# VectorE turns a step's odd projection before it inverts the odd pair's sums

## The chip, the cores and the metric

The kernel runs on one core of a Trainium2 chip. The metric is the device time of one execution in microseconds. The kernel before took 1743.75 us, the median of three runs (1740.67, 1743.75 and 1743.85).

## The reference

The input is x of shape (32, 256, 128) in fp32. Two layers follow each other, each added to its own input after a layer norm:

- `x = x + layernorm(attention(layernorm(x)))`. The attention has 16 heads of 64, runs over 256 positions of each of the 32 rows of the batch, turns q and k by rotary sine and cosine, masks causally, takes the softmax of the scores and weighs v, and projects 1024 features back to 128.
- `x = x + layernorm(block(layernorm(x)))`, where the block is a second attention (16 heads of 8, over the 32 rows at each position) and a mixture of 8 experts with the best 2 of each token.

The change lies in the first layer only. What is computed of it there:

```python
proj = x @ W_in.T + b_in                      # q, k, v: 3 * 1024 features
q, k = _rope(q, sin, cos), _rope(k, sin, cos)
att = softmax(where(mask, q @ k.T / 8, -inf))
y = (att @ v) @ W_out.T + b_out
```

## The kernel before, in words

`attention_part` works through the 32 rows of the batch one after the other, and `second_part` through the second layer afterwards. A row b has 256 positions (two tiles of 128) and eight pairs of heads, u = 0 to 7. Each engine has an order of its own, written out by hand in a function `step(b)`, and the engines meet only by semaphores. `step(b)` handles one row in four steps, s = 0 to 3. Each step deals with two pairs of heads, the even one (2s) and the odd one (2s+1), and at the same time with two projections, n = 2s and n = 2s+1, of the next row. The stages of a pair are spread over the steps, so that several rows and pairs are in flight:

- **TensorE** (L657 on) does, in this order in each step: the transposes of the probabilities of pair 2s (`turn_probs`, L641), the scores of the two pairs two ahead, 2s+2 and 2s+3 (`score`, L630, 16 matmuls for both), the products with the values of pairs 2s-1 and 2s (`weigh_values`, L653), the even projection of q of the next row (`project_qk`, L593, 6 matmuls), a side job, the transposes of pair 2s+1, the odd projection, of k, and another side job. The eight side jobs of a row share one bank, `side_p`: v2 and v3 in step 0 (parts of the value projection, L616), out0 in step 1 (output projection, L603), out1 and xT in step 2 (xT are the transposes of the normed input of the row two ahead, L609), v0 and v1 in step 3 (L616). v0 follows xT in the bank, so it waits until ScalarE and VectorE have taken xT out of it.
- **VectorE** (L528 on) does in each step: the maxima of the two pairs two ahead (`maxima`, L488, four reductions for each pair, each an instruction and a read of its accumulator), in step 3 the low half of x (`low_half_x`, L465, which reads xT's result), the inverse of the even pair's sums (`invert_sums`, L496), the turn of the even projection (`turn`, L477: two instructions that add the bias and multiply by cosine and sine), some of the layer norms' work (L519 and L525 in step 0, L459 in step 1, the output's bias L503 in steps 1 and 2, L509 and L513 in step 3), the inverse of the odd pair's sums, and the turn of the odd projection; in step 0 the statistics of the row two ahead follow (L446, L450).
- **ScalarE** takes the exponentials of the scores (L370, with their sums), copies the transposed probabilities (L357) and the heads (L363) out of PSUM, and copies v (L350) and the high half of x (L393).
- **GpSimd** weighs the probabilities of a pair by the inverse of its sums (`weigh`, L301 and L304) and adds the two parts of a turned projection into q or k (`add_turned`, L294), one of each by turns. The weighing waits for the inverse. The addition waits for the swap.
- **SP** issues the swap of halves of each turned projection (`swap_halves`, L258, four DMAs for each), and loads and stores x. Its swap n waits for the turn n.

The waits that matter around the change: `turn(row, n)` waits until TensorE has made projection n (`qk_ready`), until the swap of projection n-4 has landed and until GpSimd's addition of n-4 is done (`rotated`). `invert_sums(row, u)` waits until ScalarE has taken the exponentials of pair u (`exp_done`). `project_qk(row, n)` waits for the turn of n-1, because both projections use the one bank `qk_p`. `maxima(row, u)` waits for the scores. The exponentials wait for the maxima, `turn_probs` waits for the weighing, for the copy of the transposed probabilities of the pair before and for the copied heads.

In VectorE's step the pair u = 2s+2 is the one whose scores are taken in that step: its inverse is used by GpSimd at once, and its transposes come a step later on TensorE.

Of the kernel before, what the change touches and what calls it, by code (L numbers as in the profile page):

```python
# [78 lines left out]
def wait(engine, semaphore, value):  # L79

    if isinstance(value, int) and value <= 0:
        return
    engine.wait_ge(semaphore, value)
# [9 lines left out]
def attention_part(nc, x, w_qkv, w_out, bias_qk, bias_v, bias_out, turns, identity, masks, x1, second):  # L93
# [5 lines left out]
    with ctx:  # L99
# [100 lines left out]
        def unit(b, u, ahead):  # L200
            return b + (u + ahead) // PAIRS, (u + ahead) % PAIRS
# [224 lines left out]
        def _(dve):  # L426
# [3 lines left out]
            def split_low(part):  # L430
                of = slice(part * FEATS, (part + 1) * FEATS)
                dve.wait_ge(w_hi, part + 1)
                dve.tensor_tensor(w_hl[:, LO, of], wqkv_sb[:, of], w_hl[:, HI, of].bitcast(F32), ALU.subtract).then_inc(w_lo, 1)

            def wait_tables():
                dve.wait_ge(const_loaded, 16 * 4)

            def add_out_bias():
                dve.wait_ge(bv_product, 1)
                dve.tensor_tensor(bsum_sb[:, :], turned_p[0:1, 0:D], bout_sb[:, :], ALU.add).then_inc(bsum_made, 1)  # L440

            def normalise(row):
                dve.wait_ge(x_loaded[row.parity], row.count_of_parity(16, 16))
                xs = x_in[row.parity]
                for t in range(TILES):
                    last = dve.bn_stats(stat_in[:, t, :], xs[:, t, :])  # L446
                last.then_inc(ln_stat, 1)
                wait(dve, ln_stat, row.count(1, 1))
                for t in range(TILES):
                    last = dve.bn_aggr(mv_in[:, t, :], stat_in[:, t, :])  # L450
                last.then_inc(ln_step, 1)

            def normalise_end(row):
                xs = x_in[row.parity]
                dve.wait_ge(ln_root, row.count(2, 2))

                wait(dve, xT_ready, row.count(1, 0))
                for t in range(TILES):
                    last = dve.tensor_scalar(x_norm[:, t, :], xs[:, t, :], mv_in[:, t, 0:1], rstd_in[:, t:t + 1],  # L459
                                             ALU.subtract, ALU.mult)  # L460
                    last.then_inc(ln_step, 1)

            def low_half_x(row):
                dve.wait_ge(x_hi, row.count(1, 1))
                dve.tensor_tensor(x_hl[row.parity][:, LO, :], side_p[:, 0:COLS],  # L465
                                  x_hl[row.parity][:, HI, :].bitcast(F32), ALU.subtract).then_inc(x_lo, 1)

            def turn(row, n):

                j, side = divmod(n, 2)  # L470
                dve.wait_ge(qk_ready, row.count(8, n + 1))
                wait(dve, swapped[n % 4], row.count(2 * 64, 64 * (n // 4)))
                wait(dve, rotated, row.count(8, n - 3))
                for c in range(2):
                    col = side * PAIRS + 2 * j + c
                    part = qk_p[:, c * COLS:(c + 1) * COLS].unsqueeze(1).to_broadcast([128, 2, COLS])
                    last = dve.scalar_tensor_tensor(out=turned_ab[n % 4][:, :, c, :], in0=part, scalar=bqk_sb[:, col:col + 1],  # L477
                                                    in1=turn_sb[:, side, :, :], op0=ALU.add, op1=ALU.mult)
                last.then_inc(turned, 1)

            def maxima(row, u):

                dve.wait_ge(scores_ready, row.count(PAIRS, u + 1))
                wait(dve, exp_done, row.count(PAIRS, u - 3))
                for h in range(2):
                    for t, at, keys in BLOCKS:
                        s = scores[u % 2][:, h, at:at + keys]
                        last = dve.tensor_tensor_reduce(s, s, mask_sb[:, COLS - keys:COLS], -1.0, 3.0e38, ALU.add, ALU.min,  # L488
                                                        neg_max[u % 4][:, t, h:h + 1])
                    last.then_inc(max_done, 1)  # L490

            def invert_sums(row, u):

                dve.wait_ge(exp_done, row.count(PAIRS, u + 1))
                wait(dve, weighed, row.count(PAIRS, u - 3))
                dve.reciprocal(inv[u % 4][:, :, :], sums[u % 4][:, :, :]).then_inc(inv_done, 1)  # L496

            def add_bias(row, t):

                if t == 0:  # L500
                    wait(dve, out_step, (row + -1).count(6, 6))
                dve.wait_ge(out_ready, row.count(2, t + 1))
                dve.tensor_tensor(att[:, t, :], side_p[:, 0:D], ball_sb[:, t, :], ALU.add).then_inc(out_step, 1)  # L503

            def finish(row):

                dve.wait_ge(out_step, row.count(6, 2))
                for t in range(TILES):
                    last = dve.bn_stats(stat_out[:, t, :], att[:, t, :])  # L509
                last.then_inc(out_step, 1)  # L510
                wait(dve, out_step, row.count(6, 3))
                for t in range(TILES):
                    last = dve.bn_aggr(mv_out[:, t, :], stat_out[:, t, :])  # L513
                last.then_inc(out_step, 1)

            def finish_end(row):
                dve.wait_ge(out_root, row.count(2, 2))
                for t in range(TILES):
                    last = dve.tensor_scalar(att[:, t, :], att[:, t, :], mv_out[:, t, 0:1], rstd_out[:, t:t + 1],  # L519
                                             ALU.subtract, ALU.mult)  # L520
                last.then_inc(out_step, 1)
                dve.wait_ge(out_step, row.count(6, 5))
                dve.wait_ge(res_loaded[row.parity], row.count_of_parity(16, 16))
                wait(dve, x_stored[row.parity], row.count_of_parity(16, 0))
                dve.tensor_tensor(x_new[row.parity][:, :, :], att[:, :, :], x_res[row.parity][:, :, :],  # L525
                                  ALU.add).then_inc(out_step, 1)

            def step(b):  # L528
                nxt, prev, old, new = b + 1, b + -1, b + -2, b + 2
                if b.static and b.number() == -1:  # L530
                    dve.wait_ge(first_loaded, 16 * 2)
                    for part in range(2):
                        split_low(part)
                if b.static and b.number() == 0:
                    dve.wait_ge(const_act, 2)
                for s in range(STEPS):
                    row, u = unit(b, 2 * s, 2)
                    if row.exists():
                        maxima(row, u)
                        maxima(row, u + 1)  # L540
                    if s == 3 and new.exists():
                        low_half_x(new)
                    if row.exists():
                        invert_sums(row, u)
                    if nxt.exists():
                        turn(nxt, 2 * s)
                    if s == 0 and old.exists():
                        finish_end(old)
                    if s == 1 and new.exists():
                        normalise_end(new)  # L550
                    if s in (1, 2) and prev.exists():
                        add_bias(prev, s - 1)
                    if s == 3 and prev.exists():
                        finish(prev)
                    if row.exists():
                        invert_sums(row, u + 1)
                    if nxt.exists():
                        turn(nxt, 2 * s + 1)
                    if s == 0 and b.static and b.number() == -1:
                        split_low(2)  # L560
                        wait_tables()
                    if s == 0 and new.exists():
                        normalise(new)
                if b.static and b.number() == -1:
                    add_out_bias()

            for number in range(-2, ROWS + 2):
                step(Row(0, number))
# [793 lines left out]
```

## Time and profile before

| what | value |
|---|---|
| median of three runs | 1743.75 us (1740.67 to 1743.85) |
| the profiled execution's own time | 1744.95 us |
| its span | 1742.9 us |
| TensorE, matmuls busy | 1620.4 us (93%) |
| TensorE, weight loads busy | 1370.9 us (79%) |
| VectorE busy | 1424.3 us (82%) |
| ScalarE busy | 1197.1 us (69%) |
| GpSimd busy | 941.8 us (54%) |
| mean share of the DMA queue of SP | 21.6% |

The span is cut by the profile into 40 slices with the busy share of each engine in tenths. The attention part fills the first 24 of them, about 1050 us:

```profile
PE   5999999999999999999999994699999999999997
PEld 4788888888888888888888873588788888888886
DVE  5888888888888888888888864778878888888884
ACT  3878777787787787787877872466566666666652
POOL 2767676777776676766767762323333334333322
PEclk9999999999999999999999997899999999999998
```

PE is TensorE's matmuls, PEld its weight loads, DVE VectorE, ACT ScalarE and POOL GpSimd. PEclk is the granted clock of TensorE in tenths. In the timelines below each row has the start in us, the length in us, the engine, the line of the kernel, the operation, what it writes and reads, and the number of instructions that are merged in it; in brackets stands how long the engine was idle before it and who ended that. Matmuls are pipelined and their ends overlap the next start, so steps are measured from start to start.

### The profile page before, as it was taken

The page shows a single profiled execution, that of the slowest core. Times are in us where ns is not written, and L with a number is a line of the kernel's source. Part 1 is how long each engine was busy: PE and PEld are TensorE (multiplying, and loading weights), DVE is VectorE, ACT ScalarE, POOL GpSimd, SP SyncE. Part 2 cuts the span into 40 slices and gives each one's busy share as a digit, 9 for nine tenths or more (in the row PEclk, how much of TensorE's full clock was granted, in tenths as well). Part 3 has the DMA queues.
Part 4 walks back from the last instruction along what each step waited for, and adds up shares of the span by engine and source line. Part 5 has one row for each costly group of instructions (what it writes and reads, how often), then busy time and mean ns, then how long its engine had stood idle before and what let it go on. Part 6 is the DMA issues. An engine that isn't in the chain of part 4 may idle for free. (4 is left out here: it accounts for less than half of the span.)

```text
span 1742.9 us, 47413 instructions
## 1 busy us (share of the span) xinstructions
PE 1620.4 (93%) x14578; PEld 1370.9 (79%) x14578; DVE 1424.3 (82%) x4938; ACT 1197.1 (69%) x3427; POOL 941.8 (54%) x1256
## 2 busy tenths in 40 slices
PE   5999999999999999999999994699999999999997
PEld 4788888888888888888888873588788888888886
DVE  5888888888888888888888864778878888888884
ACT  3878777787787787787877872466566666666652
POOL 2767676777776676766767762323333334333322
PEclk9999999999999999999999997899999999999998
DMA  5233323333333333332232321000001000000000
GB/s 187 74 77 82 81 74 83 77 75 83 76 81 78 76 81 79 75 84 76 75 83 75 79 59 30 13 1 20 20 24 32 18 18 18 18 18 18 22 23 12
DMA packets 104503, 99.15 MB, mean 57 GB/s; under 512 B 20689, under 2 KB 70610, under 8 KB 104146
## 3 DMA queue, kind: packets, MB, share of 16 engines
q1 hardware_dynamic: 103536, 96.72, 21.6%
q10 hardware_dynamic: 866, 1.26, 0.2%
q8 instruction: 41, 0.67, 0.2%
q14 instruction: 60, 0.49, 0.1%
HBM read 22.41 MB, written 8.39 MB: 18 GB/s over the span
## 5 line engine op out<-in xcount | busy, mean ns | idle before, releaser
L370 ACT ACTIVATE probs<-scores,neg_max 128x256 f32<-128x256 f32 (+1 forms) x1024 | 423.2, 429 | 100.9 <-DVE neg_max L488 98.0
L477 DVE SCALAR_TENSOR_TENSOR turned_ab<-qk_p,bqk_sb,turn_sb 128x512 f32<-128x512 f32 x512 | 358.7, 742 | 13.5 <-PE qk_p L593 12.2
L294 POOL TENSOR_TENSOR qk<-turned_ab,swapped_b 128x512 f32<-128x512 f32 x256 | 328.9, 1285 | 65.7 <-DMA swapped_b<-turned_ab 52.9
L488 DVE CUSTOM_DVE_ANT_0 scores<-scores,mask_sb 128x256 f32<-128x256 f32 (+1 forms) x1024 | 327.3, 390 | 5.3 <-PE scores L630 5.3
L301 POOL TENSOR_TENSOR probs<-probs,inv 128x256 f32<-128x256 f32 x256 | 157.4, 615 | 269.1 <-DVE inv L496 268.9
L1218 PEld LDWEIGHTS down<-w_sb,mid 128*128 128x128 f32 x2048 | 247.1, 192 | 30.3 <-DVE acc L1065 14.4
L593 PE MATMUL qk_p<-x_hl,w_hl 128*128 128x256 f32 x1536 | 252.4, 301 | 15.8 <-DVE turned_ab L477 10.3
L1218 PE MATMUL down<-w_sb,mid 128*128 128x128 f32 x2048 | 253.0, 277 | 8.7 <-DVE acc L1065 6.1
L357 ACT ACTIVATE probs_T<-turned_p 128x768 f32<-128x768 f32 x256 | 208.2, 813 | 76.9 <-PE turned_p L641 72.3
L304 POOL TENSOR_SCALAR probs<-probs,inv 128x256 f32<-128x256 f32 x512 | 240.2, 483 | 0.0
L593 PEld LDWEIGHTS qk_p<-x_hl,w_hl 128*128 128x128 f32 x1536 | 200.8, 192 | 47.8 <-issue 23.3
L969 ACT ACTIVATE mid<-up 128x512 f32<-128x512 f32 x256 | 147.9, 607 | 122.6 <-PE up L1209 117.9
L641 PE MATMUL turned_p<-ident,probs 128*128 128x128 f32 x1536 | 211.4, 274 | 12.7 <-issue 9.6
L370 ACT ACTIVATION_READ_ACCUMULATOR probs<-scores,neg_max 128x1 f32 x1024 | 219.6, 214 | 0.0
L1065 DVE SCALAR_TENSOR_TENSOR acc<-down,gates,acc 128x128 f32<-128x128 f32 x512 | 142.9, 341 | 83.8 <-PE down L1218 82.2
L641 PEld LDWEIGHTS turned_p<-ident,probs 128*128 128x128 f32 x1536 | 175.9, 141 | 43.7 <-issue 26.2
L630 PE MATMUL scores<-qk 64*128 64x256 f32 (+1 forms) x2048 | 203.4, 338 | 0.0
L653 PE MATMUL turned_p<-probs_T,v_sb 128*64 128x256 f32 (+1 forms) x2048 | 194.9, 332 | 1.8 <-ACT probs_T L357 1.8
L630 PEld LDWEIGHTS scores<-qk 64*128 64x128 f32 x2048 | 167.2, 188 | 33.3 <-ACT probs L370 10.7
L653 PEld LDWEIGHTS turned_p<-probs_T,v_sb 128*64 128x64 f32 x2048 | 126.7, 136 | 54.6 <-ACT probs_T L357 2.3
L496 DVE RECIPROCAL inv<-sums 128x4 f32<-128x4 f32 x256 | 44.9, 175 | 130.8 <-ACT probs L370 130.8
L488 DVE DVE_READ_ACCUMULATOR2_ANT neg_max<- 128x1 f32 x1024 | 141.8, 139 | 0.0
(116 smaller groups left out, 2617.1 us busy)
## 6 DMA issues: line engine op xcount, KB each, us to landing
swapped_b<-turned_ab SPq DMA_DIRECT2D x1024, 64.0 KB, 2.0
x_in<-in_x SPq DMA_DIRECT2D x32, 128.0 KB, 2.2
x_res<-in_x SPq DMA_DIRECT2D x32, 128.0 KB, 2.3
x<-x_new SPq DMA_DIRECT2D x32, 128.0 KB, 1.9
xb<-x SPq DMA_DIRECT2D x16, 256.0 KB, 2.8
xr<-x SPq DMA_DIRECT2D x16, 256.0 KB, 3.0
out<-fin SPq DMA_DIRECT2D x64, 64.0 KB, 1.7
w_sb<-in_w SPq DMA_DIRECT2D x2, 1024.0 KB, 8.8
```

The lines of the kernel that those rows point to most:

```text
L294: pool.tensor_tensor(qk[row.parity][:, side, 2 * j:2 * j + 2, :], turned_ab[n % 4][:, 0, :, :], swapped_b[n % 4][:, :, :], ALU.add).then_i ...
L301: pool.tensor_tensor(p[:, :, COLS:KEYS], p[:, :, COLS:KEYS], i[:, 1, :].unsqueeze(2).to_broadcast([128, 2, 128]), ALU.mult)
L304: last = pool.tensor_scalar(p[:, h, 0:COLS], p[:, h, 0:COLS], i[:, 0, h:h + 1], 1.0, ALU.mult, ALU.mult)
L357: act.activation(probs_T[u % 2][:, :], turned_p[:, 0:2 * KEYS], ACT.Copy).then_inc(probsT_copied, 1)
L370: last = act.activation(probs[u % 4][:, h, at:at + keys], scores[u % 2][:, h, at:at + keys], ACT.Exp, scale=-1.0, bias=neg_max[u % 4][:, t ...
L477: last = dve.scalar_tensor_tensor(out=turned_ab[n % 4][:, :, c, :], in0=part, scalar=bqk_sb[:, col:col + 1], in1=turn_sb[:, side, :, :], o ...
L488: last = dve.tensor_tensor_reduce(s, s, mask_sb[:, COLS - keys:COLS], -1.0, 3.0e38, ALU.add, ALU.min, neg_max[u % 4][:, t, h:h + 1])
L593: last = pe.matmul(qk_p[:, c * COLS:(c + 1) * COLS], w_hl[:, of_w, at:at + 128], x_hl[row.parity][:, of_x, :], start=c == 0 and i == 0, st ...
L630: last = pe.matmul(scores[u % 2][:, h, at:at + keys], q[of, first:first + 128], k[of, 0:keys], start=True, stop=True)
L641: last = pe.transpose(turned_p[:, h * KEYS + to:h * KEYS + to + 128], probs[u % 4][:, h, of:of + 128], ident[:, :])
L653: last = pe.matmul(heads_p[u % 2][64 * h:64 * h + 64, first:COLS], v[:, t, f:f + HEAD_DIM], p[:, at:at + COLS - first], start=t == 0, stop ...
L1218: last = pe.matmul(down[e % 2][:, t * D:(t + 1) * D], mid[e % 2][:, half, 128 * t:128 * t + 128], w2_sb[:, e, half, :], start=half == 0, s ...
```

## The change

In VectorE's `step(b)` the turn of the odd projection is issued before the inverse of the odd pair's sums. Both functions are the same as before, and so is everything else of the step and of the other engines.

```diff
@@ -552,10 +552,10 @@
                         add_bias(prev, s - 1)
                     if s == 3 and prev.exists():
                         finish(prev)
+                    if nxt.exists():
+                        turn(nxt, 2 * s + 1)
                     if row.exists():
                         invert_sums(row, u + 1)
-                    if nxt.exists():
-                        turn(nxt, 2 * s + 1)
                     if s == 0 and b.static and b.number() == -1:
                         split_low(2)
                         wait_tables()
```

## Rows read from the trace of the kernel before

**Rows 1.** Busy us of each engine (instructions), attention part; TensorE's clock, DMA share.

```profile
60.00:1060.00 1000.00, 967.29 (x8407) 812.55 (x8406) 839.01 (x3209) 782.41 (x2765) 690.46 (x994) 1.00 0.30 77
```

**Rows 2.** Who waited for whom: us in total, times, longest.

```profile
DVE inv L496 <- ACT probs L370: 130.8, 98, 2.0
...
PE side_p L616 <- DVE x_hl L465: 12.7, 30, 0.8
```

**Rows 3.** Timeline, TensorE, step 3 of a row, then step 0.

```profile
508.16 1.58 PE L630 MATMUL scores<-qk 64*128 64x256 f32 x16
...
511.12 0.97 PE L593 MATMUL qk_p<-x_hl,w_hl 128*128 128x256 f32 x6
512.50 0.96 PE L616 MATMUL side_p<-w_hl,x_hl 128*128 128x512 f32 x3 [0.42 <-DVE x_hl L465]
...
513.88 0.97 PE L593 MATMUL qk_p<-x_hl,w_hl 128*128 128x256 f32 x6
...
516.15 1.58 PE L630 MATMUL scores<-qk 64*128 64x256 f32 x16
...
519.11 0.96 PE L593 MATMUL qk_p<-x_hl,w_hl 128*128 128x256 f32 x6
519.91 0.86 PE L616 MATMUL side_p<-w_hl,x_hl 128*128 128x512 f32 x3
...
521.58 0.97 PE L593 MATMUL qk_p<-x_hl,w_hl 128*128 128x256 f32 x6
...
523.83 1.58 PE L630 MATMUL scores<-qk 64*128 64x256 f32 x16
```

**Rows 4.** Timeline, end of step 2 and step 3: odd projection, then VectorE.

```profile
506.19 0.96 PE L593 MATMUL qk_p<-x_hl,w_hl 128*128 128x256 f32 x6
...
508.12 0.18 DVE L496 RECIPROCAL inv<-sums 128x4 f32<-128x4 f32 x1 [2.01 <-ACT probs L370]
508.23 1.41 DVE L477 SCALAR_TENSOR_TENSOR turned_ab<-qk_p,bqk_sb,turn_sb 128x512 f32<-128x512 f32 x2
509.55 0.42 DVE L488 CUSTOM_DVE_ANT_0 scores<-scores,mask_sb 128x256 f32<-128x256 f32 x1
...
512.03 0.42 DVE L465 TENSOR_TENSOR x_hl<-side_p,x_hl 128x256 fp32r<-128x256 f32 x1
...
512.45 1.37 DVE L477 SCALAR_TENSOR_TENSOR turned_ab<-qk_p,bqk_sb,turn_sb 128x512 f32<-128x512 f32 x2
```

**Rows 5.** Timeline, first row of the loop: VectorE idle until the scores are there.

```profile
40.09 1.58 PE L630 MATMUL scores<-qk 64*128 64x256 f32 x16
...
41.17 0.43 DVE L488 CUSTOM_DVE_ANT_0 scores<-scores,mask_sb 128x256 f32<-128x256 f32 x1 [2.96 <-PE scores L630]
```

**Rows 6.** Timeline, TensorE, a step 3 with no low half to take.

```profile
1018.55 1.58 PE L630 MATMUL scores<-qk 64*128 64x256 f32 x16
...
1026.29 1.58 PE L630 MATMUL scores<-qk 64*128 64x256 f32 x16
```

**Rows 7.** Timeline, steps 0 and 1: the odd inverse, GpSimd behind it, who uses it.

```profile
523.51 0.17 DVE L496 RECIPROCAL inv<-sums 128x4 f32<-128x4 f32 x1
...
523.76 0.61 POOL L301 TENSOR_TENSOR probs<-probs,inv 128x256 f32<-128x256 f32 x1 [0.97 <-DVE inv L496]
...
525.59 1.28 POOL L294 TENSOR_TENSOR qk<-turned_ab,swapped_b 128x512 f32<-128x512 f32 x1 [0.29 <-PE scores L630]
...
527.92 0.67 ACT L363 ACTIVATE heads_T<-turned_p 128x256 f32<-128x256 f32 x2
...
528.33 0.61 POOL L301 TENSOR_TENSOR probs<-probs,inv 128x256 f32<-128x256 f32 x1 [1.47 <-DVE inv L496]
...
529.39 0.82 PE L641 MATMUL turned_p<-ident,probs 128*128 128x128 f32 x6
...
531.15 0.85 PE L641 MATMUL turned_p<-ident,probs 128*128 128x128 f32 x6 [0.24 <-issue]
```

**Rows 8.** VectorE's scaling of the attention output: shortest, median and longest in ns.

```profile
L519 DVE TENSOR_SCALAR att<-att,mv_out,rstd_out x64: 316/378/1481, 106.9 to 1060.8; 128x128 f32<-128x128 f32 x64
```

## The prediction

> **What bounds the kernel now.** I read the page's busy shares first, then the busy times of the attention part, then who waited for whom, and last the timeline of one row of the loop, engine by engine. The page shows TensorE busiest over the whole span. In the attention part it is busy 967 of 1000 us, at a granted clock of 1.00, while VectorE, ScalarE and GpSimd have between 160 and 310 us to spare [rows 1]. So the end is set by TensorE's queue, and an edit on VectorE is worth only what TensorE waits for VectorE. The reader should look for such waits. There is one that comes back in every row: the value projection v0 waits for VectorE's low half of x, 30 times, 12.7 us in all, about 0.42 us each [rows 2]. VectorE's own list has the other half of the story: the inverse of the sums waited for ScalarE's exponentials 98 times, 130.8 us [rows 2], and an engine that works in order holds everything behind such a wait.
>
> One row of the loop has four steps. Step 3 begins with the scores at 508.16, step 0 of the next row at 516.15, step 1 at 523.83 [rows 3]. Steps 3 and 0 give TensorE the same work (two pairs of scores, two products with the values, two projections of q or k, two value projections, two sets of transposes), yet step 3 takes 516.15 - 508.16 = 7.99 us and step 0 takes 523.83 - 516.15 = 7.68 us. The difference, 0.31 us, lies between the two projections: even to odd is 513.88 - 511.12 = 2.76 us in step 3 and 521.58 - 519.11 = 2.47 us in step 0 [rows 3]. The 0.42 us wait of v0 stands in that stretch of step 3.
>
> **The change part by part.** Nothing is added or removed. In each step the inverse of the odd pair's sums (one instruction, 0.18 us) and the odd projection's turn (two instructions, 1.41 us) change places [rows 4]. The semaphores waited for are the same, only the order is new.
>
> First, the turn. In step 2 the odd projection runs from 506.19 for 0.96 us and so is there at 507.15, but VectorE stands at the inverse until 508.12, idle for 2.01 us, and starts the turn at 508.23 [rows 4]. With the new order the turn starts when the projection is there: step 0 shows a projection from 519.11 for 0.96 us, even turn soon behind it and done before the next projection at 521.58, so I take 507.2. It is then over at about 508.6, and the inverse follows, 0.5 us later than now.
>
> Second, what was queued behind the turn: the maxima of the next step. In step 3 they start at 509.55, that is 1.39 us after the scores begin, when the turn lets them [rows 3, 4]. With the turn and the inverse over at 508.7 they would wait for the scores themselves. The nearest row for that is one in the first row of the loop, where VectorE sat idle for the scores: scores from 40.09, first maximum at 41.17, so 1.08 us [rows 5]. New start: 508.16 + 1.08 = 509.24, which is 0.31 us earlier. The bounds of this term are 0 (the maxima don't move) and 0.79 us on the side of gain (half of the 1.58 us of scores, that is one pair, with nothing for the way to VectorE: 509.55 - 508.95 = 0.60 us). I take 0.31, from the row that shows the wait itself.
>
> Third, the low half and TensorE. The eight maxima take 512.03 - 509.55 = 2.48 us, the low half 0.42 us, and v0 starts at 512.50 [rows 3, 4]. All shift by 0.31, so v0 starts at 512.19, with 0.42 - 0.31 = about 0.1 us of wait left. By that alone the step would be 7.99 - 0.31 = 7.68 us. Then the next bound: the odd projection needs the even turn, which needs the even projection. In step 0 that chain (2.47 us from projection to projection) is what TensorE keeps to. In step 3 the even projection ends at 511.12 + 0.97 = 512.09 and the even turn starts at 512.45 now, and could start at about 512.14. So step 3 can't come below 2.47 us there: the saving is at most 2.76 - 2.47 = 0.29 us. The two answers (0.31 and 0.29) agree, and I take 0.30. A step in the last row with nothing to split shows it too: with no low half at all, scores from 1018.55 to 1026.29 are 7.74 us, although the maxima are not earlier there [rows 6].
>
> The other three steps. In steps 1 and 2 v0 has no counterpart that waits for VectorE, and step 0 keeps to the chain just named, so their maxima may start 0.3 us earlier and TensorE gains nothing.
>
> Fourth, what gets later: the inverse of the odd pair, and GpSimd's weighing behind it. The worst place is step 0, where VectorE has long work ahead of both and both are ready: the inverse moves from 523.51 by a whole pair of turns less the overlap, about 1.3 us (at most 1.41, the pair's time) [rows 7]. GpSimd's weighing then starts at 525.1 in place of 523.76. The addition behind it at 525.59 takes up 0.29 us of idle time and the next weighing at 528.33 has 1.47 us of it: 1.76 us against 1.3, so that weighing stays where it is [rows 7]. TensorE wants the late pair's weights at 529.39, and they would be ready at 525.1 + (525.59 - 0.29 - 523.76) = 526.6: a margin of 2.8 us. So I cost the late inverse at nothing. It is hidden by a pair's weights being made a whole step ahead. If that cover were gone, each row would lose up to 1.3 us. SP's queue sees the odd swaps earlier or at the same time and in the same order, no later. The next swaps also wait for GpSimd's addition of four projections before, two steps away, which moves by 1.0 us at most; I cost that at nothing too.
>
> Here a rule is worth weighing. One instruction of VectorE, that scales the attention output just ahead of the pair in question, takes between 316 and 1481 ns for the same form [rows 8]. The Trainium skill (SBUF — State Buffer, "SBUF: two separate sides") says that VectorE and GpSimd share one pair of ports as an exclusive lock: an instruction of one that reads two tensors of SBUF, or runs in a two-port mode, shuts the other out until it is over. By it the spread in that row is a collision, and moving GpSimd's work could make a new one. The work that moves (the weighing from 523.8 to 525.1 and the addition behind it) comes to lie beside statistics and maxima, which read one tensor of SBUF, so by the rule nothing is lost here; if the collision did come, it is the third rival.
>
> **The sum.** 30 waits at 0.42 us are 12.7 us; 0.12 us of each remains (0.42 - 0.30), so 12.7 - 30 x 0.12 = 9.1 us. I take 9.0 us. The profiled execution took 1744.95 us with a span of 1742.9, so it would take 1735.9. It lies 1.2 us above the median 1743.75, from which I forecast 1743.75 - 9.0 = **1734.8 us**, 0.52% faster.
>
> **The rivals.**
> (a) The wait of v0 goes altogether and the chain of the even turn gives way as well: 12.7 us saved, 1731.0. For it: the list of waits puts the whole 12.7 us down to the low half [rows 2]. Against: step 0, which has no such wait, still takes 2.47 us [rows 3].
> (b) Half the shift: the first maximum after a full set of scores comes later than 1.08 us, or the turn in step 2 starts late. 4.5 us saved, 1739.2. For it: rows 5 is a single row from the first row of the loop.
> (c) No change, 1743.8. It would be so if the maxima don't start earlier, or if earlier work on VectorE is paid back by the lock: the scaling in step 0 held for 1.48 - 0.32 = 1.16 us more. The copy of the heads at 527.92 + 0.67 = 528.59, fed by these maxima, is wanted by the transposes at 529.39, a margin of 0.8 us; the rest, 0.36 us in 30 rows, is 10.8 us lost against 9.0 gained, 1745.5. Against it: neither GpSimd's addition beside that instruction nor the inverse that starts it is moved.
> (d) Slower: the late inverse reaches TensorE. The place is step 1, GpSimd's weighing from 528.33, wanted by the transposes at 531.15 [rows 7]. It ends at about 529.87, so it has 1.28 us of margin on top of GpSimd's 1.76: it decides from an inverse that is late by 3.0 us, against the 1.3 worked out. Were there no margin, it would cost 1.3 us in 30 rows, 39 us, less 9: 1774. For it: GpSimd starts both weighings, at 523.76 and at 528.33, out of an idle wait for an inverse [rows 7], so it does follow every delay of one. Against: the delay needed is more than twice the one that the order brings.
>
> **Numbers.** Forecast 0.74, (a) 0.08, (b) 0.07, (c) 0.07, (d) 0.04. No change can be told from one below 0.2% (3.5 us). Faster by more: 0.74 + 0.08 and most of (b), 0.87; within: 0.09; slower: 0.04. The range is 1731.0 to 1739.5: from rival (a) to rival (b), which leaves (c) and (d) and a little of the edges outside. It also holds the spread of the three runs before, 3.2 us.
>
> **What would show it.** In the changed kernel the idle time of the inverse behind ScalarE should nearly vanish from VectorE's waits, and idle time ahead of the turns and of the maxima appear in its place. The first maximum of step 3 should come 1.08 us after the scores begin, v0's wait be 0.1 us, step 3 last 7.69 us, and the other three steps what they last now. GpSimd's weighing in step 0 should start 1.3 us later with no new wait of TensorE. The forecast is wrong if step 3 stays at 7.99 (rivals b and c), or if steps 0 to 2 grow (d).

## The result

The changed kernel takes 1733.89 us, the median of four runs (1732.80 to 1735.87), where the kernel before took 1743.8 us (four runs, 1740.67 to 1744.10) beside it. The ratio is 0.9948, with a 95% interval of 0.9931 to 0.9966. That is 9.9 us or 0.5% less; forecast were 1734.8 us and 9.0 us less. Run again later on another occasion, it took 1732.43 us against 1743.8 us, a ratio of 0.9938 (0.9924 to 0.9951).

The profiled execution of the changed kernel took 1735.87 us, with a span of 1732.9 us: 10.0 us less than the span before. First the busy times of the attention part (columns as in [rows 1]) and the list of waits (as in [rows 2]):

```profile
60.00:1060.00 1000.00, 970.15 (x8406) 812.69 (x8404) 850.23 (x3223) 786.22 (x2766) 689.14 (x1001) 1.00 0.31 77
```

```profile
DVE turned_ab L477 <- PE qk_p L593: 76.7, 135, 1.8
...
DVE scores L488 <- PE scores L630: 48.9, 96, 3.0
...
PEld side_p L616 <- DVE x_hl L465: 6.2, 30, 0.2
...
DVE inv L496 <- ACT probs L370: 5.7, 3, 2.0
```

VectorE's idle time has changed its cause. Before, the inverse waited 130.8 us for ScalarE with everything queued behind it [rows 2]. Now it waits 5.7 us, and VectorE's idle time stands ahead of the turns (76.7 us) and of the maxima (48.9 us), where nothing that is ready is held up. v0's wait for the low half has left the list of the matmuls; what is left of it is 0.2 us each on the weight loads.

The same two steps as in [rows 3], from the timeline of TensorE and the weight load of v0. Step 3 of a row begins at 503.56, step 0 at 511.25 and step 1 at 518.95:

```profile
503.56 1.58 PE L630 MATMUL scores<-qk 64*128 64x256 f32 x16
...
506.52 0.98 PE L593 MATMUL qk_p<-x_hl,w_hl 128*128 128x256 f32 x6
507.49 0.96 PE L616 MATMUL side_p<-w_hl,x_hl 128*128 128x512 f32 x3
...
509.00 0.97 PE L593 MATMUL qk_p<-x_hl,w_hl 128*128 128x256 f32 x6
...
511.25 1.58 PE L630 MATMUL scores<-qk 64*128 64x256 f32 x16
...
516.70 0.77 PEld L593 LDWEIGHTS qk_p<-x_hl,w_hl 128*128 128x128 f32 x6 [0.39 <-DVE turned_ab L477]
516.70 0.97 PE L593 MATMUL qk_p<-x_hl,w_hl 128*128 128x256 f32 x6 [0.15 <-DVE turned_ab L477]
...
518.95 1.58 PE L630 MATMUL scores<-qk 64*128 64x256 f32 x16
```

And VectorE at the end of step 2 and in step 3, as in [rows 4]:

```profile
502.59 1.41 DVE L477 SCALAR_TENSOR_TENSOR turned_ab<-qk_p,bqk_sb,turn_sb 128x512 f32<-128x512 f32 x2 [1.08 <-PE qk_p L593]
503.91 0.17 DVE L496 RECIPROCAL inv<-sums 128x4 f32<-128x4 f32 x1
504.53 0.43 DVE L488 CUSTOM_DVE_ANT_0 scores<-scores,mask_sb 128x256 f32<-128x256 f32 x1 [0.45 <-PE scores L630]
...
507.02 0.42 DVE L465 TENSOR_TENSOR x_hl<-side_p,x_hl 128x256 fp32r<-128x256 f32 x1
...
507.53 1.41 DVE L477 SCALAR_TENSOR_TENSOR turned_ab<-qk_p,bqk_sb,turn_sb 128x512 f32<-128x512 f32 x2
```

Step 3 now takes 511.25 - 503.56 = 7.69 us, as step 0 does (7.70 here). It took 7.99 us. The maxima start 0.97 us after the scores begin, in place of 1.39 us, and VectorE is idle for 0.45 us ahead of them: they wait for the scores and no longer for the turn. Over the loop, steps 0 to 2 are what they were (7.7, 8.1 and 8.1 us).

Where the 10.0 us of span came from, by the starts of the scores of step 3 in the second row of the loop and thirty rows later: 61.88 and 1018.55 before, 61.47 and 1008.81 after. The stretch between them is 956.67 us before and 947.34 us after, 9.33 us less. That is the gain of the loop. The 0.41 us ahead of it and the 0.26 us behind it are no larger than what separates two executions of one kernel: when the changed kernel was run again, the same scores started at 61.84. Of the 9.33 us, 29 rows give 0.30 us each, about 8.7 us, and the first row 0.16 us. Most of the rest, 0.34 us, is one step 3 of 8.33 us before, whose scores start at 603.79. There the odd turn starts 0.28 us late behind the inverse (603.75 for 0.18 us), and the profile names nobody for it:

```profile
604.21 1.41 DVE L477 SCALAR_TENSOR_TENSOR turned_ab<-qk_p,bqk_sb,turn_sb 128x512 f32<-128x512 f32 x2 [0.28 <-issue]
```

This is no accident of one execution. Two of the kernels below, which keep the old order in step 2, have the same idle time and a long step in the same row (8.33 and 8.29 us), and no kernel in which that turn is issued earlier has such a step 3.

### The profile page after: what moved, and what is told of

Same layout as the page of the kernel before. It is cut to its first block and busy times, and to the rows that moved or that the text cites. A ratio compares the mean times of both kernels' runs of the same rounds, so it can differ in the third digit from the quotient of the medians.

```text
span 1732.9 us, 47413 instructions
## 1 busy us (share of the span) xinstructions
PE 1623.4 (94%) x14578; PEld 1371.4 (79%) x14578; DVE 1431.2 (83%) x4938; ACT 1200.7 (69%) x3427; POOL 936.5 (54%) x1256
## 5 line engine op out<-in xcount | busy, mean ns | idle before, releaser
L477 DVE SCALAR_TENSOR_TENSOR turned_ab<-qk_p,bqk_sb,turn_sb 128x512 f32<-128x512 f32 x512 | 360.2, 745 | 77.1 <-PE qk_p L593 76.7
L488 DVE CUSTOM_DVE_ANT_0 scores<-scores,mask_sb 128x256 f32<-128x256 f32 (+1 forms) x1024 | 328.7, 394 | 49.1 <-PE scores L630 48.9
L593 PE MATMUL qk_p<-x_hl,w_hl 128*128 128x256 f32 x1536 | 252.1, 300 | 16.4 <-DVE turned_ab L477 9.6
L593 PEld LDWEIGHTS qk_p<-x_hl,w_hl 128*128 128x128 f32 x1536 | 200.5, 191 | 51.7 <-issue 23.1
L653 PE MATMUL turned_p<-probs_T,v_sb 128*64 128x256 f32 (+1 forms) x2048 | 194.9, 332 | 1.8 <-ACT probs_T L357 1.8
L653 PEld LDWEIGHTS turned_p<-probs_T,v_sb 128*64 128x64 f32 x2048 | 126.7, 136 | 54.6 <-ACT probs_T L357 2.3
L488 DVE DVE_READ_ACCUMULATOR2_ANT neg_max<- 128x1 f32 x1024 | 145.5, 142 | 0.0
L603 PE MATMUL side_p<-wout_sb,heads_T 128*128 128x128 f32 x1024 | 124.9, 275 | 1.0 <-ACT heads_T L363 0.6
```

The lines of the kernel that those rows point to most:

```text
L593: last = pe.matmul(qk_p[:, c * COLS:(c + 1) * COLS], w_hl[:, of_w, at:at + 128], x_hl[row.parity][:, of_x, :], start=c == 0 and i == 0, st ...
L653: last = pe.matmul(heads_p[u % 2][64 * h:64 * h + 64, first:COLS], v[:, t, f:f + HEAD_DIM], p[:, at:at + COLS - first], start=t == 0, stop ...
```

## Experiments

The times of the runs below are medians of the runs of each kernel. The comparison is always with the kernel before on the same chip, which took 1744.28 us beside the first four, 1743.04 us beside the next three, 1743.8 us beside three more and 1742.9 us beside the last two. In kernels with lines added, the line numbers stand one to three higher.

**Step 2 alone.** The old order everywhere but in step 2.

```diff
+                    if nxt.exists() and (s == 2):
+                        turn(nxt, 2 * s + 1)
                     if row.exists():
                         invert_sums(row, u + 1)
-                    if nxt.exists():
+                    if nxt.exists() and not (s == 2):
                         turn(nxt, 2 * s + 1)
```

> The kernel before, with the two changed places swapped in step 2 of each row alone. My theory: the whole gain comes from the maxima of step 3, which stand behind the odd turn of step 2; step 3 falls from 7.99 to 7.69 us, the other steps stay at 7.68, 8.10 and 8.10, and the time is 1734.5 us (within 1.5 of the changed kernel). Rival: the gain is spread over the steps (each odd turn freed a bit of TensorE), and one step in four brings about a quarter, 1741.3 us.

Measured: 1732.19 us, ratio 0.9934 (0.9921 to 0.9948). In the timeline of TensorE the steps from 503.68 on are 7.70, 7.68, 8.10 and 8.10 us. The whole gain is there, from one of the four swaps in a row.

**All but step 2.** The same edit with the two conditions exchanged.

> The kernel before, with the places swapped in steps 0, 1 and 3, and the old order in step 2. My theory: no gain in the loop, step 3 stays at 7.99 us, and the late inverses (1.2 us in step 0) cost nothing; 1743.5 us, with at most 0.5 us off at the start of the loop. Rival of the spread gain: about 1736 us. Rival of the late inverse, that the late inverses cost something which the gain of step 2 hid: above 1746 us.

Measured: 1743.29 us, ratio 0.9998 (0.9989 to 1.0007). Step 3 stays at 7.99 us. Three of the four swaps neither gain nor lose anything that the whole time shows; the thirty rows take 956.12 us against 956.67. The two runs together show the place: the odd turn of step 2, ahead of the maxima of step 3. They also show that the late inverses of the other steps cost nothing.

**The low half of x alone, earlier.** The kernel before, with the low half between the maxima of the two pairs.

```diff
                     if row.exists():
                         maxima(row, u)
-                        maxima(row, u + 1)
                     if s == 3 and new.exists():
                         low_half_x(new)
+                    if row.exists():
+                        maxima(row, u + 1)
```

> The kernel before, with the low half of x in step 3 taken between the maxima of the two pairs, 1.2 us earlier; the odd inverse and turn keep the old order. It takes v0's wait away and leaves the even turn where it is. Theory A, that v0's wait is what costs (so my sum: 30 waits of 0.42 us): the wait goes, step 3 falls to about 7.7 us, 1735 us. Theory B, that step 3 is as much bound by VectorE's list down to the even turn (maxima, low half, inverse, turn, 513.82 us) on which the odd projection waits (513.88): v0's wait goes from the list of waits, a wait of the odd projection for the turn of some 0.4 us comes in its place, step 3 stays at 7.99 us and the time at 1743.8 us.

Measured: 1741.24 us, ratio 0.9989 (0.9980 to 0.9998). The timeline of its step 3, which begins at 507.31, first TensorE and then the even turn on VectorE:

```profile
507.31 1.58 PE L631 MATMUL scores<-qk 64*128 64x256 f32 x16
...
511.08 0.86 PE L617 MATMUL side_p<-w_hl,x_hl 128*128 128x512 f32 x3
511.88 0.85 PE L642 MATMUL turned_p<-ident,probs 128*128 128x128 f32 x6
513.00 0.98 PE L594 MATMUL qk_p<-x_hl,w_hl 128*128 128x256 f32 x6 [0.27 <-DVE turned_ab L477]
...
515.25 0.92 PE L631 MATMUL scores<-qk 64*128 64x256 f32 x8
...
511.56 1.38 DVE L477 SCALAR_TENSOR_TENSOR turned_ab<-qk_p,bqk_sb,turn_sb 128x512 f32<-128x512 f32 x2
```

v0 starts 3.77 us into the step with no wait; before it started after 4.34 us with a wait of 0.42. But the step takes 515.25 - 507.31 = 7.94 us, only 0.05 less, for now the odd projection waits for the even turn. That turn starts 4.25 us into the step, against 512.45 - 508.16 = 4.29 us before [rows 3, 4]. Theory B holds in the main; the wait that came is 0.27 us on the matmuls in place of some 0.4, and the time did not stay quite where it was, as the interval lies just under 1 (the steps account for 1.5 us). The wait that the profile named, 30 times 0.42 us, was worth next to nothing by itself: behind it stood a second path, through the same VectorE list to the even turn, that ended at nearly the same time. The counterpart, with the even turn earlier and v0's wait left as it is, was not run.

**The same edit in the changed kernel.**

> The changed kernel, with the low half of x between the maxima of the two pairs. It takes away the rest of v0's wait. My theory: the chain even projection, even turn, odd projection (2.47 us) is what binds step 3 now, so step 3 stays at 7.69 us and the time at 1733.9 us. Rival: v0's remaining 0.1 us still counts; step 3 falls to 7.6 us and the time to 1731 us.

Measured: 1733.87 us, ratio 0.9941 (0.9928 to 0.9955), step 3 at 7.69 us. The odd projection waits for the even turn here (0.16 us on the matmuls). The even turn starts 1.02 us after the even projection here (507.81 against 506.79), as it does in step 0 of the changed kernel (515.23 against 514.21), so it waits for the projection and not for VectorE's list. So the changed kernel's step 3 is bound by the chain even projection, even turn, odd projection, and v0's rest of a wait is covered.

**The inverse put off.** In the changed kernel, the odd inverse of step 0 is taken out and issued in step 1, behind the maxima of the first pair.

```diff
                     if row.exists():
                         maxima(row, u)
+                    if b.exists() and s == 1:
+                        invert_sums(b, 3)
+                    if row.exists():
                         maxima(row, u + 1)
...
-                    if row.exists():
+                    if row.exists() and s != 0:
                         invert_sums(row, u + 1)
```

> The changed kernel, with the odd inverse of step 0 alone put off to step 1, behind the maxima of the first of its two pairs: some 2.0 us later than in the changed kernel, 3.2 us later than in the kernel before. My theory, that a late inverse has a margin in GpSimd's idle time (0.47 us before the next weighing) and in the time to TensorE's transposes (1.4 us), 1.9 us together: nothing or a tenth of a us per row, 1734 to 1738 us. Rival, that a late inverse costs from the first tenth of a us: 2.0 us a row, 1795 us.

Measured: 1734.65 us, ratio 0.9952 (0.9939 to 0.9966). Counted from the start of step 1, the inverse stood at 523.51 - 523.83 = -0.32 us in the kernel before [rows 3, 7]; here it starts at +2.76 us (522.83, with the scores at 520.07), so 3.08 us later. Step 1 grows from 8.10 to 8.13 us in this row, and takes between 8.09 and 8.23 us in the others.

**The inverse put off further,** behind the maxima of both pairs of step 1: as above, with the call behind `maxima(row, u + 1)`.

> The changed kernel, with the odd inverse of step 0 put off to step 1 behind the maxima of both its pairs: some 3.2 us later than in the changed kernel. My theory: past the margin of 1.9 us the delay reaches TensorE one for one, step 1 grows by about 1.4 us in each of 31 rows, 1774 to 1780 us, with a wait of the transposes for GpSimd in the trace. Rival without a margin: 3.2 us a row, 1833 us. Rival that TensorE has other slack to take it up: under 1740 us.

Measured: 1775.42 us, ratio 1.0179 (1.0161 to 1.0197). Step 1 of a row, TensorE first, then the start of GpSimd's weighing of the late pair and of the next one:

```profile
538.82 1.58 PE L632 MATMUL scores<-qk 64*128 64x256 f32 x16
...
544.68 0.64 PEld L643 LDWEIGHTS turned_p<-ident,probs 128*128 128x128 f32 x6 [0.33 <-POOL probs L304]
...
547.40 0.87 PE L643 MATMUL turned_p<-ident,probs 128*128 128x128 f32 x6 [1.15 <-POOL probs L304]
548.21 1.58 PE L632 MATMUL scores<-qk 64*128 64x256 f32 x16
...
543.10 0.61 POOL L301 TENSOR_TENSOR probs<-probs,inv 128x256 f32<-128x256 f32 x1 [5.43 <-DVE inv L496]
...
545.82 0.61 POOL L301 TENSOR_TENSOR probs<-probs,inv 128x256 f32<-128x256 f32 x1
```

The inverse starts at 542.85, 4.03 us into the step and 4.35 us later than in the kernel before. The prediction put the margin at 1.76 us of GpSimd's idle time and 1.28 us to the transposes, 3.04 us together. So 1.31 us should be left over; step 1 takes 548.21 - 538.82 = 9.39 us, which is 1.29 more than 8.10. The wait shows where it was placed, at the transposes of the even pair (547.40), with GpSimd working from 543.10 on without a pause. The late pair's own transposes, at 544.68, waited too, by 0.33 us on the weight loads: their larger margin had run out as well. Rival (d) is real, and decides from the point that was worked out for it; the change stays 1.9 us under it.

**The even projection earlier.** What still binds steps 0 and 3 is the even turn's chain, so the projection that starts it is moved between the two products, in all steps. From the changed kernel, on TensorE:

```diff
                     if before.exists():
                         weigh_values(before, m)
-                    if b.exists():
-                        weigh_values(b, 2 * s)
...
                     if nxt.exists():
                         project_qk(nxt, 2 * s)
+                    if b.exists():
+                        weigh_values(b, 2 * s)
```

> The changed kernel, with TensorE's even projection between the two products with the values, not behind both: it is made 0.7 us earlier. My theory: what still binds steps 0 and 3 is the chain even projection, even turn, odd projection, in which TensorE waits about 0.15 us; the turn can start earlier by up to 0.3 us in step 0 and by 0.1 us in step 3, so steps 0 and 3 fall to 7.55 and 7.6 us and the time by 6 to 8 us, to about 1727 us. Rival: the second product comes 0.75 us later, the heads are copied later, and the odd pair's transposes wait for that copy, so nothing is gained or some us are lost: 1734 to 1745 us.

Measured: 1748.69 us, ratio 1.0035 (1.0021 to 1.0048). The wait for the turn is gone and steps 0 and 3 fall to 7.62 us, less than expected, but steps 1 and 2 grow from 8.10 to 8.44 us. Neither theory had that. The matmuls of L593, L603 and L616 fill the whole array (128*128), those of the products L653 half of its columns (128*64), those of the scores half of its rows (64*128). In this order the shape changes twice more than before. That these changes are what costs is a theory at this point; the runs below test it. No wait comes in its place: the late copy of the heads, the rival's mechanism, doesn't show.

**The same in steps 0 and 3 alone.**

> The changed kernel, with TensorE's even projection between the two products with the values in steps 0 and 3 alone. The run that had it in all steps lost 0.34 us in each of steps 1 and 2 and gained 0.07 us in each of steps 0 and 3, where the wait for the even turn went. My theory: both are additive by steps; steps 0 and 3 take 7.62 us, steps 1 and 2 8.10 us, a row 31.44 in place of 31.57 us, and the time is 4 us under the changed kernel, about 1729.5 us. Rival: the steps hang together (the loss moves to other steps), 1734 us or more.

Measured: 1731.45 us, ratio 0.9925 (0.9911 to 0.9938). Steps 3 and 0 take 7.63 us, steps 1 and 2 8.09 and 8.10, a row 31.45 us. By steps it is as expected. The whole time is only 1.0 us under the changed kernel run beside it (1732.43), where the steps give 30 x 0.12 = 3.6 us; the loop does end 3.6 us sooner (the scores of the same step at 1005.20 and 1008.83), and the rest of the span, which the edit does not touch, was 725.9 against 722.0 us in these two executions, whose granted clocks were 0.982 and 0.985.

**The even projection first.** It stands ahead of both products, in steps 0 and 3:

```diff
+                    early = b.exists() and s in (0, 3)
+                    if nxt.exists() and early:
+                        project_qk(nxt, 2 * s)
                     if before.exists():
                         weigh_values(before, m)
                     if b.exists():
                         weigh_values(b, 2 * s)
...
-                    if nxt.exists():
+                    if nxt.exists() and not early:
                         project_qk(nxt, 2 * s)
```

> The changed kernel, with TensorE's even projection ahead of both products with the values in steps 0 and 3. My theory of the loss in steps 1 and 2 of the run before: each change of the tile shape between neighbouring matmuls (128 columns of the array to 64 and back) costs TensorE some 0.1 us. Here there is one change less than with the projection between the products, so steps 0 and 3 take about 7.53 us and the time is 8 to 9 us under the changed kernel, 1725 us. Rival, no cost of the change of shape but of being early: 7.62 us as in the other run. Rival: the copy of the heads comes too late for the odd pair's transposes, which then wait, 7.7 us or more, 1734 us or above.

Measured: 1722.57 us, ratio 0.9882 (0.9867 to 0.9897), so 9.9 us less than the changed kernel beside it. Step 0 takes 7.48 us and step 3 7.57 us. Its timeline on TensorE, step 0 and the start of step 1:

```profile
506.31 1.58 PE L630 MATMUL scores<-qk 64*128 64x256 f32 x16
507.82 0.98 PE L593 MATMUL qk_p<-x_hl,w_hl 128*128 128x256 f32 x6
508.73 1.52 PE L653 MATMUL turned_p<-probs_T,v_sb 128*64 128x256 f32 x16
...
511.55 0.95 PE L593 MATMUL qk_p<-x_hl,w_hl 128*128 128x256 f32 x6
...
513.78 1.58 PE L630 MATMUL scores<-qk 64*128 64x256 f32 x16
```

The step takes 513.78 - 506.31 = 7.47 us; the wait of the odd projection for the turn is gone from it, on the weight loads too.

Beside the last two ran the changed kernel itself.

> The changed kernel itself, to stand beside the other two on the same chip: 1732 to 1735 us, steps 7.69, 7.68, 8.10 and 8.10 us.

Measured: 1732.43 us, ratio 0.9938 (0.9924 to 0.9951), with steps of 7.69, 7.68, 8.10 and 8.10 us.

**Projection first in all steps,** to price the change of shape where no wait can hide it: as above, with `early = b.exists()`.

> As the run with the even projection ahead of both products (steps 0 and 3: 7.48 and 7.57 us), but in all four steps. Steps 1 and 2 have no wait for the even turn, so only a cost can show there. My theory, one more change of the tile shape at 0.15 to 0.17 us each (0.34 us for two of them in the run that had the projection between the products): steps 1 and 2 take 8.26 us, a row 31.55 us, about 1732.5 us. Rival, that the loss was of two parts of one product being apart and not of the changes: 8.10 us, 1722.5 us.

Measured: 1735.64 us, ratio 0.9955 (0.9939 to 0.9972). Steps 1 and 2 take 8.30 us, 0.20 more than 8.10, so one more change costs 0.20 us here, a little over the 0.15 to 0.17 expected. Step 1 of this kernel, and below it the same step of the changed kernel:

```profile
519.54 1.58 PE L630 MATMUL scores<-qk 64*128 64x256 f32 x16
521.05 0.98 PE L593 MATMUL qk_p<-x_hl,w_hl 128*128 128x256 f32 x6
521.95 1.52 PE L653 MATMUL turned_p<-probs_T,v_sb 128*64 128x256 f32 x16
523.40 1.86 PEld L603 LDWEIGHTS side_p<-wout_sb,heads_T 128*128 128x128 f32 x16 [0.17 <-issue]
523.40 2.05 PE L603 MATMUL side_p<-wout_sb,heads_T 128*128 128x128 f32 x16
525.29 0.82 PE L641 MATMUL turned_p<-ident,probs 128*128 128x128 f32 x6
```

```profile
518.95 1.58 PE L630 MATMUL scores<-qk 64*128 64x256 f32 x16
520.46 1.52 PE L653 MATMUL turned_p<-probs_T,v_sb 128*64 128x256 f32 x16
521.91 0.77 PEld L593 LDWEIGHTS qk_p<-x_hl,w_hl 128*128 128x128 f32 x6 [0.17 <-issue]
...
522.73 1.95 PE L603 MATMUL side_p<-wout_sb,heads_T 128*128 128x128 f32 x16
524.51 0.82 PE L641 MATMUL turned_p<-ident,probs 128*128 128x128 f32 x6
```

From start to start, the projection takes 0.90 us ahead of the product in the first and 0.82 us ahead of the output projection in the second; the output projection takes 1.89 us behind the product and 1.78 us behind the projection. These two differences, 0.08 and 0.11 us, make up the 0.20 to 0.01 us. The projection also differs in type from its neighbours: L593 reads operands that are split into high and low halves, in fp32r, where L653 and L603 read plain fp32. But the type explains neither difference. In both orders the projection is followed by plain fp32, and the output projection takes longer behind the product, which is of its own type, than behind the projection, which is not. The number of changes of type is the same in either order. The idle 0.17 us of the weight loads, for which the profile names nobody, stand behind the products each time, ahead of L603 in the first and of L593 in the second. So the change of shape fits all of it, and parts of one product set apart, the rival, are ruled out as the cause. What no run separates is the shape from anything else in which a group and its neighbour differ, as the order was moved and never the shape alone.

**Projection first and the low half early.** The projection ahead of both products in steps 0 and 3, and the low half between the maxima, both in the changed kernel.

> The even projection ahead of both products in steps 0 and 3, and the low half of x between the maxima of the two pairs. In the changed kernel the early low half did nothing, as the chain through the even turn bound step 3 anyway. With that chain out of the way my theory is that v0's remaining wait is what keeps step 3 at 7.57 us against 7.48 us in step 0: it falls to 7.48 us and the time by 2.7 us, to 1720 us. Rival: nothing again, 7.57 us and 1722.5 us.

Measured: 1720.86 us, ratio 0.9875 (0.9858 to 0.9891), the fastest kernel of this study. Step 3 falls from 7.57 to 7.53 us, half of what was expected, and v0 no longer waits for VectorE. Step 3 of this kernel:

```profile
498.55 1.58 PE L631 MATMUL scores<-qk 64*128 64x256 f32 x16
...
502.40 1.38 DVE L477 SCALAR_TENSOR_TENSOR turned_ab<-qk_p,bqk_sb,turn_sb 128x512 f32<-128x512 f32 x2
...
503.83 0.96 PE L594 MATMUL qk_p<-x_hl,w_hl 128*128 128x256 f32 x6
```

Where the 0.06 us come from that it still takes over step 0 can be read here. The even turn ends at 503.78, and the odd projection starts 0.05 us later, about the distance at which it waits for the turn by name in step 0 of the changed kernel (516.64 and 516.70); in step 0 the turn is over 0.22 us before (511.09 and 511.31). So by these rows VectorE's list down to the even turn, with the low half in it, still sets step 3. With the low half early that turn starts 3.85 us into the step, against 3.88 us without (502.63 and 498.75), and these 0.03 us are most of what the step gained. No run moved that turn by itself. The whole time is 1.7 us under the kernel with the projection first alone, which was run on another occasion, so by the times alone the two can't be told apart; by the steps they can.

## Why the prediction was right, and where a step of it was not

The size, the sign and the place were right: 9.9 us measured against 9.0 forecast, in step 3 of each row, by way of the maxima that stood behind step 2's odd turn. Step by step:

- **The turn starts with the projection.** Forecast at 507.2, that is 0.96 us before the scores of step 3. It starts at 502.59, 0.97 us before them.
- **The maxima start at 1.08 us into the step.** They start at 0.97 us. The term taken from [rows 5] was 0.11 us too long: the shift is 0.42 us and not 0.31. It didn't show in the sum, because the next bound, the even turn's chain, took over at 0.29 us. That the two answers agreed, 0.31 and 0.29, was luck.
- **Step 3 falls to 7.69 us by the chain of 2.47 us.** It is 7.69 us, and the two projections are 509.00 - 506.52 = 2.48 us apart. The run with the low half early in the changed kernel shows that this chain is the bound: without v0's wait the step stayed at 7.69 us. By it rival (a) fell.
- **The price is 30 waits of v0.** This step failed, though its number fits. The prediction took the gain out of v0's wait and named the even turn only as the floor to come. The run with the low half early in the kernel before took that wait away and gained 0.05 us a row. In the kernel before, the odd projection started at 513.88, and the even turn ended at 512.45 + 1.37 = 513.82 [rows 3, 4]: those rows show the second path. The change pays because it moves the start of the maxima, and with it both. The number held because the 0.30 us of the sum came from the length of the chain, 2.47 us, and not from the wait.
- **v0's remaining wait.** Forecast at 0.1 us; the matmuls' row has none, the weight loads' has 0.2 us (6.2 us in 30). It costs nothing, as the chain covers it.
- **The late inverse.** Forecast 1.3 us late, measured 1.18 us, by the starts against step 1: 519.81 - 518.95 = 0.86 us after its start and 0.32 us before it. GpSimd took it up in idle time: of the 1.47 us ahead of its next weighing 0.47 us are left, where the forecast leaves 0.46. No wait of TensorE came. The margin of 3.0 us was met to 0.02 us by the run that went past it.

```profile
519.81 0.17 DVE L496 RECIPROCAL inv<-sums 128x4 f32<-128x4 f32 x1
...
523.30 0.61 POOL L301 TENSOR_TENSOR probs<-probs,inv 128x256 f32<-128x256 f32 x1 [0.47 <-DVE inv L496]
```

- **The other steps gain nothing.** Two runs show it, one with step 2 alone and one with all but step 2.
- **The shared ports.** The scaling of the attention output took 316 to 1481 ns before [rows 8], and in the changed kernel:

```profile
L519 DVE TENSOR_SCALAR att<-att,mv_out,rstd_out x64: 317/344/1327, 106.0 to 1051.0; 128x128 f32<-128x128 f32 x64
```

The spread is much the same (median 378 ns before, 344 after). That instruction is not the one beside the work that moved. Nor did that work or its neighbours get longer: GpSimd's weighing took 615 ns before and 612 ns after in the median, its addition 1284 and 1280 ns, and VectorE's statistics of x beside them 276 and 270 ns. So no new collision shows. What makes the spread was not tested.

0.9 us more came than forecast. 0.3 us of it is the long step of 8.33 us before, which the forecast didn't know of. The rest lies outside the loop, where two executions of one kernel differ by more, so that the medians come as near to the forecast as this is partly luck; in the loop 9.33 us were gained against 9.0 forecast.

## What to carry to other kernels

Before a wait on the busiest engine is taken for the price, look at what that engine needs next: if what its next instruction waits for ends within a tenth of a us of the same time, both paths must move, and only an edit ahead of the point where they part brings anything. Where an engine works in order, put the instruction that is ready first and the one whose user has slack last, and work the slack out through every queue behind it (here 1.76 + 1.28 us), for past it each tenth is paid in full. Judge small edits by the length of a step in the timeline, which here repeated to 0.04 us in nearly every row, rather than by the whole time.

## What the runs showed of the hardware

In this kernel one more change of the tile shape between neighbouring groups of matmuls in a step went with 0.20 us more (8.10 to 8.30 us, in two steps of each row), and two more with 0.34 us (8.10 to 8.44 us). The Trainium skill (TensorEngine Tiling (Array Packing), "Key Properties") says that changing the tiling mode drains TensorE. By that rule an order with fewer changes is shorter, and the runs agree with it, at 0.17 to 0.20 us for each. The type of the operands doesn't account for it, as said above; the shape alone was not varied.

A wait of TensorE cost more here than its bracket on the matmuls. In step 0 the matmuls of the odd projection show 0.15 us of waiting, their weight loads 0.39 us. Taking that wait away at the price of one more change of shape brought the step from 7.68 to 7.48 us, and at the price of two more to 7.62 us. With the prices measured in steps 1 and 2, 0.20 and 0.34 us, the wait was worth 0.40 us both times, close to the figure on the weight loads. That the prices are the same in step 0 is taken over and not measured.

The span behind the start of the last step 3 of the loop varied between 718.1 and 725.9 us from one profiled execution to another, in kernels that are nearly the same there. The longest went with the lowest granted clock of an execution, 0.982, and the shortest with the highest, 0.987; nothing was run to show that the one makes the other. From 60 to 1060 us the granted clock was 0.99 to 1.00 in every kernel, at the higher of its two levels (2.4 GHz), and steps are the same at either: 7.69 us for step 3 of the changed kernel at 1.00, and 7.69 us with the low half early at 0.99.
